# First pass of a four-layer graph network: the one-hot matrices of a batch by four comparisons with a number per lane, in place of one with two inputs

## The diff under test

One `tensor_tensor` of VectorE, which compares 128x512 numbers of a repeated index row with 128x512 numbers read from four columns by stride 0, becomes four `tensor_scalar` instructions of 128x128, each of which compares the index row with one number per lane. The fourth one signals. The values written are the same.

```diff
-                    v.tensor_tensor(onehot[:, b % 2], s.iota_row[:, :].unsqueeze(1).broadcast_to((P, B4, P)),
-                                    s.rel_col[:, steps4(base, b, lag)].unsqueeze(2).broadcast_to((P, B4, P)),
-                                    ALU.is_equal).then_inc(onehot_ready, 1)
+                    for i in range(B4):
+                        at = bass.ds((base + (b - lag)) * B4 + i, 1)
+                        m = v.tensor_scalar(onehot[:, b % 2, i], s.iota_row[:, :], s.rel_col[:, at], None, ALU.is_equal)
+                    m.then_inc(onehot_ready, 1)
```

## The computation

```python
neigh = jax.ops.segment_sum(feat[edge_src], edge_dst, num_segments=N_NODES)   # first layer
h = (1.0 + eps[0]) * feat + neigh
h = jnp.maximum(h @ W1 + b1, 0.0) @ W2 + b2
...
x = _layernorm(x + h)      # then three more layers, each with gathers and segment sums
```

## Baseline

| what | us |
|---|---|
| median of three runs | 10744.25 |
| profiled execution | 10763.78 |
| its span | 10762.0 |
| GpSimd busy | 6979.1 (65%) |
| TensorE busy, multiplication | 5954.8 (55%) |
| VectorE busy | 5766.7 (54%) |
| the 1664 gathers of the first pass (L363, from x) | 1641.4 busy, 553.8 idle before them |
| the 1664 gathers of the last pass (L363, from x_saved) | 1572.6 busy, 656.8 idle before them |

### Its profile

How to read it: one execution, slowest core, us unless ns; L and a number is a source line. 1 busy time by engine, 2 the same in 40 slices (tenths; PEclk the granted TensorE clock), 3 DMA queues, 4 the chain that set the end, 5 groups by cost and what they waited for, 6 DMA issues and landing times. The chain is left out here.

```text
span 10762.0 us, 152824 instructions
## 1 busy us (share of the span) xinstructions
PE 5954.8 (55%) x28786; PEld 5101.5 (47%) x28787; DVE 5766.7 (54%) x19865; ACT 1470.5 (14%) x5251; POOL 6979.1 (65%) x7510
## 2 busy tenths in 40 slices
PE   2333333366999999986333333336666533333335
PEld 2333333345777777776333333336666433333334
DVE  5444444424777777777655555544444444444442
ACT  0000000012444444443000000000000000000001
POOL 4777777732777777741777777764444377777772
PEclk5555555556999999997555555555555555555555
DMA  4111121201222222211111111111111011111113
GB/s 133 53 58 60 57 62 52 65 14 42 53 53 53 53 53 53 53 43 31 53 53 53 53 53 53 53 48 50 50 50 50 23 27 27 27 27 27 27 27 21
DMA packets 432423, 508.46 MB, mean 47 GB/s; under 512 B 155819, under 2 KB 283612, under 8 KB 431736
## 3 DMA queue, kind: packets, MB, share of 16 engines
q0 software_dynamic: 214864, 230.46, 10.0%
q1 hardware_dynamic: 214293, 274.28, 8.8%
q10 hardware_dynamic: 3218, 3.20, 0.1%
HBM read 359.50 MB, written 147.90 MB: 47 GB/s over the span
## 5 line engine op out<-in xcount | busy, mean ns | idle before, releaser
L1359 POOL DMA_INDIRECT scattered<-work x1664 | 1626.2, 977 | 841.3 <-issue 505.7
L363 POOL DMA_INDIRECT work<-message_table,work x1664 | 1603.7, 964 | 823.8 <-issue 505.9
L363 POOL DMA_INDIRECT work<-in_x_dram,work x1664 | 1641.4, 986 | 553.8 <-issue 409.9
L363 POOL DMA_INDIRECT work<-x_saved,work x1664 | 1572.6, 945 | 656.8 <-issue 398.9
L443 PE MATMUL psum<-work 128*128 128x65 f32 x3328 | 813.6, 424 | 1347.6 <-DMA work<-in_x_dram,work 1294.6
L1578 PE MATMUL psum<-work 128*128 128x64 f32 x3328 | 817.5, 428 | 1330.7 <-DVE work L1598 706.2
L1388 PE MATMUL psum<-X,work 128*128 x3328 | 817.5, 425 | 1325.3 <-DVE work L1426 1275.6
L443 PEld LDWEIGHTS psum<-work 128*128 128x128 f32 x3328 | 740.3, 328 | 1421.0 <-issue 1293.7
L1578 PEld LDWEIGHTS psum<-work 128*128 128x128 f32 x3328 | 741.6, 328 | 1406.7 <-issue 1362.4
L1388 PEld LDWEIGHTS psum<-X,work 128*128 128x128 f32 x3328 | 741.5, 328 | 1401.4 <-issue 1401.4
L500 DVE TENSOR_TENSOR arena<-psum,arena 128x65 f32 x1664 | 375.3, 226 | 1225.1 <-PE psum L443 1034.2
(11 more groups left out here) (256 smaller groups left out, 9201.1 us busy)
## 6 DMA issues: line engine op xcount, KB each, us to landing
scattered<-work SPq DMA_DIRECT2D x17, 3532.0 KB
work<-scattered SPq DMA_DIRECT2D x208, 272.0 KB, 2.7
work<-reset_rows SPq DMA_DIRECT2D x416, 128.0 KB, 2.9
work<-rel_rows SPq DMA_DIRECT2D x416, 128.0 KB, 3.1
work<-in_x_dram,work POOLq DMA_INDIRECT x1664, 2.4
work<-message_table,work POOLq DMA_INDIRECT x1664, 2.4
scattered<-work POOLq DMA_INDIRECT x1664, 2.2
work<-x_saved,work POOLq DMA_INDIRECT x1664, 2.4
```

Source lines behind the costliest of these rows:

```text
L363: pool.indirect_dma_start(ring_rows(b % RING, i), None, table, bass.IndirectOffsetOnAxis(ap=slots[:, b, i:i + 1], axis=0)).then_inc(landed ...
L1359: pool.indirect_dma_start(s.scattered, bass.IndirectOffsetOnAxis(ap=at, axis=0), rows[:, b, i, :], None).then_inc(sent[b], 16)
```

## Expected

The prediction took GpSimd's issue of gathers to bound the first pass. A 64 us gain, less a few microseconds for remaining losses, with VectorE's added time zero, gave 10744 - 58 = 10686 us, range 10670 to 10740 us.

## Measured

Run time stayed within half a per cent, down by 0.42%.

The kernel with the change takes 10706.47 us (median of five runs, 10698.0 to 10708.94) against 10751.86 us for the kernel before (five runs, 10734.9 to 10757.88): ratio 0.9958, 95% interval 0.9943 to 0.9972, so 0.42% faster. The profiled execution took 10706.47 us, its span is 10704.7 us.

The account below looks back on a forecast made before the run.

Parts of the forecast that it names:

- GpSimd's issue of gathers bounds the pass: First pass, 400 to 2300 us: 1468 gathers fill 1443.0 us, idle before them 447.4, nearly all "issue", about 0.30 per gather.
- A gather that starts just after the comparison waits for its end: First pass: a gather starting 0.08 us after the wide comparison began takes 1.43 us; one starting 0.02 us before takes 0.94.
- 0.038 us per gather, 64 us for the pass, by comparison with the last pass: First pass: 1.288 us per gather against the last pass's 1.249; the difference, over 1664 gathers, is the wide comparison's price.
- Six microseconds off for the bucket count and gathers that still meet a short comparison: First pass: a few microseconds off the 64 us gain, as the bucket count and remaining meetings may keep some loss.
- VectorE's extra time costs nothing: First pass: four short comparisons take some 1.1 us per batch against 0.70, counted as zero; VectorE idles about half of 5.1 us.
- The rival, short comparisons holding GpSimd for the whole run of four: First pass: gathers sit out all four, loss 64 us becomes about 160, time near 10840 us; slower by over 0.2%: 0.07.
- 10686 us, a gain of 58: Whole kernel: predicted time 10744 - 58 = 10686 us; chance of faster by over 0.2% is 0.80.

## Looking back

### Why the prediction was right, and what it left open

The main cause of the gain: GpSimd sets the pace of the first pass, and one wide VectorE comparison per batch, reading two inputs from SBUF for 0.70 us, kept most gathers that started during it waiting until it ended (183 of 257 between 400 and 2200 us). The four short ones hardly do (14 gathers, the longest 1.03 us). The gathers of the pass went from 1641.4 to 1577.5 us and the first pass, from the first to the last gather's start, from 2147.3 to 2083.4 us. The proof is the wide comparison left whole at 0.69 us with its index row read from PSUM instead of SBUF: gathers of 1576.4 us, and 10709.21 us in all, against 10769.78 us for the kernel before on the same chip.

- *GpSimd's issue of gathers bounds the pass.* Right: gathers and the 0.30 us before each still fill the whole window (1800.9 of 1800 us), and the pass shortened by what the gathers lost. That nearly all of the idle time is "issue" was read too generously: the row gave it 360.2 of 447.4 us and put the rest down to VectorE. It changes nothing, since each gap was 0.30 us all the same.
- *A gather that starts just after the comparison waits for its end.* Right, and sharper than said: the 183 that waited ended 0.81 to 0.83 us after the comparison did. This fits the Trainium skill, page "SBUF — State Buffer", section "Who interferes with whom": a VectorE instruction with both inputs in SBUF contends with GpSimd's reads there, one with at most one outside the two-port modes does not; the run with one input in PSUM shows the second half, with none of 1443 gathers over 0.965 us. The same section says that whoever issues first blocks the other. The traces show both directions: in the kernel before, a gather that started within the first 0.044 us of the comparison took its usual 0.94 to 0.95 us, and the comparison took 0.72 to 0.77 us in place of 0.69. But a gather under way does not block for its whole length: 192 comparisons began during one, and they took 0.70 us and the gathers 0.943 us on average.
- *0.038 us per gather, 64 us for the pass, by comparison with the last pass.* Right: 1.288 us became 1.249 us, and the gathers lost 63.9 us in one pair of profiles and 64.1 us in another.
- *Six microseconds off for the bucket count and gathers that still meet a short comparison.* Not needed inside the pass. The bucket count (1.94 us, every fourth turn) delays nothing: none of the gathers between 400 and 2200 us that started during it took over 0.965 us, before or after the change. The gathers that still meet a short comparison are 14 of 1442.
- *VectorE's extra time costs nothing.* Right: it became 98 us busier, and the pass still followed the gathers. The four short comparisons took 0.95 us per batch; the 1.1 us of the prediction is that of the last pass's form, which multiplies as well.
- *The rival, short comparisons holding GpSimd for the whole run of four.* Wrong: four short comparisons with two inputs each, 0.9 us together, made no gather between 400 and 2200 us longer than 1.09 us. A gather gets in between two instructions.
- *10686 us, a gain of 58.* The measured median gained 10751.86 - 10706.47 = 45.4 us (37.8 from the 10744.25 that the forecast started from), and 10706.47 us is inside the range. The term in the first pass was sized right; the total is blurred by the rest. The two profiled executions differ by 57.3 us, that of before being 12 us above the median of its runs. A later stretch of unchanged code took between 3786.4 and 3797.6 us over eight profiles. Which stage made the other executions of the kernel before faster is open, since only profiled ones have a trace.

How much each half of the change did: cut in four but with two inputs in SBUF, the gathers took 1590.3 us, 51 of the 64 us; undivided with a number per lane (the time then is that of one-hot matrices filled from one step's numbers) they took 1585.0 us, 56 of the 64. Two profiles of one kernel differ by about 5 us in this sum, so 51 and 56 are not told apart. Either half would have done most of it, and in total time the two (10711.74 and 10711.24 us) are not told apart from the run with the index row in PSUM (10709.21 us).

### What to carry to other kernels

Where GpSimd's indirect DMAs set the pace, look at the duration of single gathers and at what VectorE was running when the long ones started; a group's mean of 983 ns beside a shortest of 940 hides one in eight that waits, for up to half a microsecond. Cut the long VectorE instruction that reads two inputs from SBUF, or move one of its inputs to PSUM: VectorE time is cheap there, a gather's wait is not. Price such a loss from a stage of the same kernel that has the same gathers and another VectorE form, and expect the total to show it only within what the other stages vary.

### What the runs showed of the hardware that was not expected

- Which of the two waits depends on the start. In the kernel before, a gather that started up to 0.044 us after the two-input comparison took its usual 0.94 us, and the comparison gave way by up to 0.07 us. From 0.044 us on the gather waited, and ended 0.82 us after the comparison. The gather's delay is the long one, up to 0.52 us.
- With a number per lane, a gather under way holds VectorE up. Of the short comparisons of the kernel with the change, between 400 and 2200 us, the 143 that began 0.5 to 0.6 us after a gather's start took 0.43 us on average and ended 0.99 to 1.00 us after that start; those that began 0.2 to 0.4 us after it took 0.28 us. The four short comparisons with two inputs took 0.28 us even when they began 0.5 to 0.6 us after a gather's start, so at that point only the form with a number per lane is held. It costs nothing here, since the gathers bound the pass.
- The one-input comparison is not free of it: 128x512 with a number per lane took 0.49 us, against 0.69 with two inputs, and a gather that started 0.11 us into it took 1.20 us; one that started in its first 0.1 us took at most 0.95 us. The page "SBUF — State Buffer" of the Trainium skill, section "Who interferes with whom", names `tensor_scalar` among those that can enter a two-port mode and contend then; the shorter time and the wait agree with it, but no run here shows the mode itself.
- A second wide comparison right behind the first added 29 us to the gathers where one cost 64. A gather delayed by the first is already under way when the second begins: of the 277 long gathers between 400 and 2200 us, 234 started in the first and 43 in the second.
